# Sums of squared FFN tiles moved from GpSimd to VectorE, with reordered queues around them, in a Mamba block between two half FFNs

## The edit

VectorE adds the `gsq` tiles (three adds for the halves r = 0 and 2, two for r = 1 and 3), and GpSimd adds none; the last add of one half of an accumulated tile to the other is gone, so the sums take 8 or 16 small matmuls in each half. In the first FFN ScalarE writes `ghi`, by a copy with a scale, instead of VectorE, and `w_center` is made before the split of pair (0, 2). In the scan stage the taps of blocks 3 and 4 (first half) stand ahead of the dt chain on VectorE, and those of (0, 1) behind it. In the second FFN the norm of tokens 0 to 255 is listed before the last gate, the output product of the last tile takes the place of seven filler matmuls ahead of the hidden products, ScalarE squares `yg` before it copies `ygT`, and the projections are interleaved otherwise.

The parts for the correction path that no tile takes here, and the constant of the filler matmuls, are cut from the diff.

```diff
@@ -222,15 +222,11 @@
 
         def pooled(r):
 
-            return list(range(PAIRS if r >= 2 and r % 2 == 0 else PAIRS - 1))
-
-        def folded(r):
-
-            return r >= 2
+            return PAIRS - r % 2
 
         def acc_steps(r):
 
-            return sum(len(pooled(q)) - 1 + folded(q) for q in range(r))
+            return sum(pooled(q) - 1 for q in range(r))
 
         def since(eng, sem, value):
@@ -271,18 +267,6 @@
                 pool.wait_ge(s_var, u + 1)
                 nc.gpsimd.tensor_tensor(xrstd[:, u % 2, :], xvar[:, u % 2, :], neg_half[:, :], ALU.pow).then_inc(s_rstd, 1)
 
-            def squares(r, pairs):
-
-                acc = gsq[:, r % 2, 0, :]
-                for j in pairs:
-                    done = acc_steps(r) + j - 1
-                    pool.wait_ge(s_gsq, PAIRS * r + j + 1)
-                    since(pool, s_acc, done)
-                    nc.gpsimd.tensor_tensor(acc, acc, gsq[:, r % 2, j, :], ALU.add).then_inc(s_acc, 1)
-                if folded(r):
-                    pool.wait_ge(s_acc, acc_steps(r) + len(pairs))
-                    nc.gpsimd.tensor_tensor(acc[:, 0:HALF], acc[:, 0:HALF], acc[:, HALF:2 * HALF], ALU.add).then_inc(s_acc, 1)
-
             def ffn_scale(r):
 
                 pool.wait_ge(s_ep, 4 * r + 4)
@@ -306,11 +290,8 @@
 
             norm(0)
             norm(1)
-            squares(0, pooled(0)[1:])
-
-            squares(1, [1])
+
             ffn_scale(0)
-            squares(1, [2])
             norm(2)
             ffn_scale(1)
             norm(3)
@@ -341,8 +322,6 @@
             norm(4)
             rms_scale(TILES - 1)
             norm(5)
-            squares(2, pooled(2)[1:])
-            squares(3, pooled(3)[1:])
             ffn_scale(2)
             ffn_scale(3)
@@ -384,6 +362,11 @@
                 act.wait_ge(s_gelu, i + 1)
                 since(act, s_pj, r - 1)
                 nc.scalar.activation(gsq[:, r % 2, j, :], g[:, i % 3, :], ACT.Square).then_inc(s_gsq, 1)
+
+            def top(r, j):
+                i = r * PAIRS + j
+                act.wait_ge(s_gelu, i + 1)
+                nc.scalar.activation(pair_view(ghi, r, j), halves(g[:, i % 3, :]), ACT.Copy, scale=g_scale).then_inc(s_ghi, 1)
 
             def hidden(r):
                 for j in range(PAIRS):
@@ -416,22 +399,31 @@
                 nc.scalar.activation(w_proj_mag[:, rows, :], w_proj_raw[:, rows, :], ACT.Abs, accum_out=proj_abs[:, k:k + 1]).then_inc(s_abs2, 1)
             act.wait_ge(s_fcs, 6)
             gelu(0, 0)
+            top(0, 0)
             high(1)
             proj_sign(0)
             gelu(0, 1)
+            top(0, 1)
             proj_sign(1)
+            gelu(0, 2)
+            top(0, 2)
             square(0, 0)
-            for j in range(2, PAIRS):
-                gelu(0, j)
-                square(0, j - 1)
-            square(0, PAIRS - 1)
+            square(0, 1)
+            gelu(0, 3)
+            top(0, 3)
+            square(0, 2)
             gelu(1, 0)
+            top(1, 0)
+            square(0, 3)
+            gelu(1, 1)
+            top(1, 1)
             square(1, 0)
-            gelu(1, 1)
+            gelu(1, 2)
+            top(1, 2)
             square(1, 1)
-            gelu(1, 2)
+            gelu(1, 3)
+            top(1, 3)
             square(1, 2)
-            gelu(1, 3)
             square(1, 3)
 
             act.wait_ge(l_small, 16 * (len(SMALL) + 1))
@@ -542,16 +534,16 @@
                 if n >= 1:
                     turned(n - 1)
                     squared(n - 1)
+            squared(TILES - 1)
             turned(TILES - 1)
-            squared(TILES - 1)
             high(4)
             gelu(2, 0)
             gelu(2, 1)
             square(2, 0)
             gelu(2, 2)
+            high(5)
             square(2, 1)
             gelu(2, 3)
-            high(5)
             square(2, 2)
             gelu(3, 0)
             square(2, 3)
@@ -626,11 +618,19 @@
             def hidden(r, j):
 
                 i = r * PAIRS + j
-                dve.wait_ge(s_gelu, i + 1)
-                nc.vector.tensor_scalar(pair_view(ghi, r, j), halves(g[:, i % 3, :]), g_scale, None, ALU.mult).then_inc(s_ghi, 1)
+                if r >= 2:
+                    dve.wait_ge(s_gelu, i + 1)
+                    nc.vector.tensor_scalar(pair_view(ghi, r, j), halves(g[:, i % 3, :]), g_scale, None, ALU.mult).then_inc(s_ghi, 1)
                 dve.wait_ge(s_ghi, i + 1)
                 nc.vector.scalar_tensor_tensor(pair_view(glo, r, j), halves(g[:, i % 3, :]), g_scale, pair_view(ghi, r, j),
                                                ALU.mult, ALU.subtract).then_inc(s_glo, 1)
+
+            def squares(r, j):
+
+                acc, done = gsq[:, r % 2, 0, :], acc_steps(r) + j - 1
+                dve.wait_ge(s_gsq, PAIRS * r + j + 1)
+                since(dve, s_acc, done)
+                nc.vector.tensor_tensor(acc, acc, gsq[:, r % 2, j, :], ALU.add).then_inc(s_acc, 1)
 
             def moments(r):
@@ -706,20 +706,24 @@
                 nc.vector.scalar_tensor_tensor(flat(w_proj_tern)[:, rows], w_proj_mag.rearrange("p a b -> p (a b)")[:, rows], proj_s[:, 1:2],
                                                w_proj_sign[:, rows], ALU.is_gt, ALU.mult).then_inc(s_tern_proj, 1)
             hidden(0, 1)
-            hidden(0, 2)
 
             dve.wait_ge(s_tern_proj, 2)
             dve.wait_ge(s_colsum, 1)
             for b in range(0, KG, 2):
                 nc.vector.scalar_tensor_tensor(w_center[:, b:b + 2, 0:DM], w_proj_tern[:, b:b + 2, :], float(HID),
                                                ps_colsum.unsqueeze(1).to_broadcast([P, 2, DM]), ALU.mult, ALU.subtract).then_inc(s_center, 1)
+            hidden(0, 2)
             hidden(0, 3)
+            squares(0, 1)
             hidden(1, 0)
-
+            squares(0, 2)
             hidden(1, 1)
+            squares(0, 3)
             hidden(1, 2)
+            squares(1, 1)
             moments(0)
             hidden(1, 3)
+            squares(1, 2)
 
             added(0)
             stats(2)
@@ -745,6 +749,8 @@
             dve.wait_ge(l_small, 16 * (len(SMALL) + 1))
             taps(0, 0)
             taps(2, 0)
+            taps(3, 0)
+            taps(4, 0)
             dve.wait_ge(s_dte, 1)
             nc.vector.tensor_scalar(dt_one[:, :], dt_exp[:, :], 1.0, None, ALU.add).then_inc(s_one, 1)
             dve.wait_ge(s_one, 1)
@@ -769,8 +775,7 @@
             nc.vector.tensor_tensor(csm[:, :].rearrange("h (c t) -> h c t", t=Q), chunks,
                                     mid[:, :].unsqueeze(2).to_broadcast([P, CPH, Q]), ALU.subtract).then_inc(s_dtc, 1)
 
-            taps(3, 0)
-            taps(4, 0)
+            taps(0, 1)
             dve.wait_ge(s_exps, 3)
             nc.vector.tensor_tensor(shrink_dt[:, :], shrink[:, :], dt[:, :], ALU.mult).then_inc(s_sdt, 1)
             nc.vector.tensor_tensor(end_diag[:, :, :], end_exp[:, :].unsqueeze(2).to_broadcast([P, CPH, HEADS]),
@@ -778,7 +783,6 @@
             nc.vector.tensor_reduce(low[:, :], mid[:, :], axis=AX.X, op=ALU.min).then_inc(s_low, 1)
             dve.wait_ge(s_low, 1)
             nc.vector.tensor_scalar(beyond[:, :], low[:, :], -LIMIT, None, ALU.is_lt).then_inc(s_low, 1)
-            taps(0, 1)
             taps(5, 0)
             taps(2, 1)
             taps(3, 1)
@@ -854,24 +858,29 @@
                     mask(n + 1)
                 if n == TILES - 1:
                     stats(4)
+                    normed(4)
                 scanned(n)
                 gate(n)
-            normed(4)
             residual(TILES - 2)
             rest(4)
-            hidden(2, 0)
             residual(TILES - 1)
             stats(5)
+            hidden(2, 0)
+            normed(5)
             hidden(2, 1)
-            normed(5)
             hidden(2, 2)
+            squares(2, 1)
             rest(5)
             hidden(2, 3)
+            squares(2, 2)
             hidden(3, 0)
+            squares(2, 3)
             hidden(3, 1)
             hidden(3, 2)
             moments(2)
+            squares(3, 1)
             hidden(3, 3)
+            squares(3, 2)
             added(2)
             moments(3)
             added(3)
@@ -956,15 +967,15 @@
 
             def square_sums(r):
 
-                sums = [(j, b) for j in range(len(pooled(r)), PAIRS) for b in range(2)] + [(0, b) for b in range(2 - folded(r))]
+                sums = [(j, b) for j in [*range(pooled(r), PAIRS), 0] for b in range(2)]
                 pe.wait_ge(s_gsq, PAIRS * (r + 1))
                 for j, b in sums:
                     if (j, b) == (0, 0):
                         pe.wait_ge(s_acc, acc_steps(r + 1))
                     for e in range(HT):
-                        last = nc.tensor.matmul((ps_p, ps_q)[r % 2][:, e, SUMSQ:SUMSQ + 1], gsq[:, r % 2, j, b * HALF + e * P:b * HALF + (e + 1) * P],
-                                                ones_sb[:, 0:1], start=False, stop=((j, b) == sums[-1]), skip_group_check=True)
```

(26 more changed lines are left out.)

## The program it belongs to

```python
def bitlinear(x, w):                      # layer_norm eps 1e-6
    xn = layer_norm(x)                    # the clip of absmax_quant only rounds
    return einsum('bsd,od->bso', absmax_quant(xn), ternarize_weights(w))

def ffn(x, w_fc, w_proj):
    return bitlinear(gelu(bitlinear(x, w_fc), approximate=False), w_proj)

def attn(u):                              # per sample: 512 tokens of 256
    z, xBC, dt_raw = split(u @ in_proj_w.T, [512, 768, 64])
    xBC = silu(causal_conv(xBC, conv_w, 4 taps) + conv_b)
    x, B, C = split(xBC, [512, 128, 128])
    dt = softplus(dt_raw + dt_bias)
    y = chunked_scan(x in 64 heads of 8, dt, -exp(A_log), B, C) + x * D
    yg = y * silu(z)
    return (yg * rsqrt(mean(yg * yg) + 1e-5) * norm_weight) @ out_proj_w.T

x = x + 0.5 * ffn(layernorm(x), w_fc, w_proj)
x = x + attn(layernorm(x))
x = x + 0.5 * ffn(layernorm(x), w_fc, w_proj)      # x is (8, 512, 256) float32
```

## Baseline

| what | value |
|---|---|
| time, median of 3 runs | 142.48 us (140.76 to 143.61) |
| profiled execution, its time | 141.97 us |
| its span on the slowest core (3) | 140.2 us; the other cores 134.0 to 138.1 us |
| PE (TensorE) busy | 108.8 us, 78% |
| DVE (VectorE) busy | 96.3 us, 69% |
| ACT (ScalarE) busy | 63.4 us, 45% |
| POOL (GpSimd) busy | 37.9 us, 27% |
| chain of waits, shares of the span | PE 47%, DVE 29%, DMA 8%, issue 5%, ACT 5%, POOL 2% |
| first FFN, 18 to 46 us | PE 21.94, DVE 23.00, ACT 15.81, POOL 8.34 us busy; granted clock 0.94 |
| products and convolution, 46 to 79 us | PE 28.52, DVE 21.28, ACT 19.88, POOL 7.01 us busy; granted clock 0.84 |
| scan, 79 to 105 us | PE 24.68, DVE 21.86, ACT 7.55, POOL 7.24 us busy; granted clock 1.00 |
| second FFN, 118 to 130 us | PE 10.92, DVE 10.97, ACT 6.24, POOL 7.64 us busy; granted clock 0.86 |

### Its profile

One profiled execution on the slowest core, in us unless ns is written; L12 is line 12 of the kernel. 1 busy time (PEld: TensorE's weight loads), 2 busy tenths in 40 slices (PEclk: granted clock), 3 DMA queues, 4 the chain that ended last, 5 costly groups with the idle time before them and its releaser, 6 DMA issues.

```text
span 140.2 us, 1711 instructions; the slowest of 8 cores (134.0 to 140.2 us)
## 1 busy us (share of the span) xinstructions
PE 108.8 (78%) x558; PEld 70.7 (50%) x558; DVE 96.3 (69%) x205; ACT 63.4 (45%) x124; POOL 37.9 (27%) x53
## 2 busy tenths in 40 slices
PE   0666497369995997459999999898999895997900
PEld 0132375248994785247544424263464773776800
DVE  0402999999394662975498298968975479899740
ACT  3237689355911176705787921405034544382000
POOL 1200102530064231004103340230633023389320
PEclk9999999968999599955999999999999998699755
DMA  3989972000000000000000000000000000000022
GB/s 101 218 180 294 358 229 85 0 7 0 2 0 0 5 0 0 0 0 0 0 0 0 0 0 0 5 0 0 2 0 0 0 5 2 0 0 2 12 68 82
DMA packets 3580, 5.80 MB, mean 41 GB/s; under 512 B 1264, under 2 KB 2672, under 8 KB 3440
## 3 DMA queue, kind: packets, MB, share of 16 engines
q1 hardware_dynamic: 3280, 5.59, 13.8%
q10 hardware_dynamic: 288, 0.07, 0.2%
HBM read 5.13 MB, written 0.52 MB: 40 GB/s over the span
## 4 chain that ended last, share of the span: by engine, by line
PE 47%; DVE 29%; DMA 8%; issue 5%; ACT 5%; POOL 2%; SPq 1%; POOLq 0%; DVEq 0%; ACTq 0%
DMA x<-in_u 8%; DVE glo L632 5%; PE ps_p L991 4%; PE ps_c L1171 4%; DVE ghi L630 4%; PE ps_a L1066 3%; PE ps_p L1140 3%; PE ps_q L1147 3%; PE ps_q L1066 3%; PE ps_p L1080 3%; PE ps_a L1080 2%; PE ps_a L951 2%; DVE xn L617 2%; PE ps_a L953 2%; PE ps_q L991 2%
## 5 line engine op out<-in xcount | busy, mean ns | idle before, releaser
L951 PE MATMUL ps_a<-xhi,w_fc_tern 128*128 128x256 f16 x64 | 16.9, 300 | 4.1 <-DVE w_fc_tern L677 2.4
L281 POOL TENSOR_TENSOR gsq<-gsq 128x512 f32<-128x512 f32 x9 | 12.4, 1383 | 17.2 <-ACT gsq L386 16.9
L380 ACT ACTIVATE g<-ps_a,fc_s 128x512 f32<-128x512 f32 x16 | 11.0, 685 | 13.4 <-PE ps_a L953 11.2
L953 PE MATMUL ps_a<-xlo,w_fc_tern 128*128 128x256 f16 x64 | 16.9, 299 | 0.0
L632 DVE SCALAR_TENSOR_TENSOR glo<-g,fc_s,ghi 128x512 f16<-128x512 f32 x16 | 14.9, 930 | 0.6
L630 DVE TENSOR_SCALAR ghi<-g,fc_s 128x512 f16<-128x512 f32 x16 | 11.5, 720 | 2.5 <-ACT g L380 2.5
L601 DVE BATCH_NORM_STATS2 xstat<-x 128x6 f32<-128x256 f32 x12 | 4.5, 418 | 10.4 <-DMA x<-in_u 10.3
L991 PE MATMUL ps_p<-w_center,ghi 128*128 128x257 f16 x32 | 9.0, 310 | 3.3 <-DVE w_center L714 3.3
L951 PEld LDWEIGHTS ps_a<-xhi,w_fc_tern 128*128 128x128 f16 x64 | 7.0, 109 | 7.5 <-DVE xlo L624 4.3
L272 POOL TENSOR_TENSOR xrstd<-xvar,neg_half 128x2 f32<-128x2 f32 x6 | 4.6, 762 | 21.5 <-DVE xvar L609 21.5
L386 ACT ACTIVATE gsq<-g 128x512 f32<-128x512 f32 x16 | 9.8, 628 | 0.1
(11 more groups left out here) (172 smaller groups left out, 244.1 us busy)
## 6 DMA issues: line engine op xcount, KB each, us to landing
w_in_raw<-in_w_in SPq DMA_DIRECT2D x1, 1344.0 KB, 15.8
w_fc_raw<-in_w_fc SPq DMA_DIRECT2D x2, 512.0 KB, 6.7
w_proj_raw<-in_w_proj SPq DMA_DIRECT2D x2, 512.0 KB, 12.2
x<-in_u SPq DMA_DIRECT2D x2, 256.0 KB, 7.2
w_out_sb<-in_w_out SPq DMA_DIRECT2D x1, 512.0 KB, 6.6
out<-x SPq DMA_DIRECT2D x4, 128.0 KB, 2.7
spread_sb<-in_spread SPq DMA_DIRECT2D x1, 256.0 KB, 10.9
keep_sb<-in_chunk_keep SPq DMA_DIRECT2D x1, 128.0 KB, 11.8
```

Source lines behind the costliest of these rows:

```text
L281: nc.gpsimd.tensor_tensor(acc, acc, gsq[:, r % 2, j, :], ALU.add).then_inc(s_acc, 1)
L380: nc.scalar.activation(g[:, i % 3, :], ps_a[i % 2][:, :], ACT.Gelu, scale=fc_scale).then_inc(s_gelu, 1)
L951: nc.tensor.matmul(ps_a[i % 2][:, b * HALF:(b + 1) * HALF], w_fc_tern[:, k, cols], xhi[STAGE[u]][:, k, tok], start=(k == 0), stop=False)
L953: last = nc.tensor.matmul(ps_a[i % 2][:, b * HALF:(b + 1) * HALF], w_fc_tern[:, k, cols], xlo[STAGE[u]][:, k, tok], start=False, stop=(k = ...
```

## Expected

The prediction took VectorE's queue, or TensorE waiting for it, to set the end of three stretches. Minus 3 (first FFN), 5 (products) and 3 us (second FFN) made minus 11 of 142.5: 131.5 us likeliest, range 128 to 136.

## On the chip

New time over old: 0.9454, so faster.

The kernel after took 133.87 us (median of 4 runs, 133.29 to 143.15), the kernel before beside it 141.91 us (140.76 to 143.61). The ratio is 0.9454, with a 95% interval of 0.9365 to 0.9543: faster by about 8 us. Undisturbed runs are compared; the run at 143.15 us had one die at a lower clock and is left out of the ratio.

What follows compares the result with a forecast made beforehand.

Steps and rivals of the forecast that it cites:

- Products, minus 5 us: Products stretch: moved taps fill a 2.46 us VectorE gap; TensorE's idle and slow clock are worth over 6 us; minus 5.
- the limit behind them, VectorE's later taps: Products stretch: once TensorE's wait and slow clock are gone, VectorE's remaining taps bind, leaving minus 5 us of over 6.
- Second FFN, minus 3 us: Second FFN: 5.4 us of stretched operations, five adds give back 3.5, earlier norm hides more, norm costs 0.7; minus 3.
- the reordered norm of the last tokens: Second FFN: the earlier norm of the second half hides more; no size given.
- The feared outcome: Stretched operations are no contention; VectorE keeps them plus ten adds, about 7 us; about 147 us; chance of slower 0.02.
- The norm ahead of the last gate costs some 0.7 us: Norm listed before the scan's last gate: a cost of some 0.7 us, counted in the second FFN's minus 3 us.
- First FFN, minus 3 us: First FFN: without contention w_center starts about 3 us sooner; VectorE loses eight 0.48 us ghi, gains five 0.69 us adds.
- another outcome: First FFN, in the no-contention case of about 147 us: ScalarE binds with its eight copies; chance of slower 0.02.

## Review

### Why the prediction was right in the whole and wrong in two of its steps

**Main cause.** The kernel went from 141.9 to 133.9 us mainly because VectorE does the taps of convolution blocks 3 and 4 before the dt chain. TensorE had waited 3.57 us for them, to get their PSUM banks back, and then ran eight matmuls and a part of the next eight below full clock. That move alone, on the kernel before, gave 134.5 us against 141.75; all the rest of the change without it gave 139.3 against 141.2. So the taps bring 5.5 to 7.3 us by the two runs. The stretch of the products fell from 29.0 us to 23.4 between the kernel after with the taps put back and the kernel after. Of this some 3.9 us lie ahead of the waiting products, which is the wait, and 1.8 behind their start, which is the clock. Fillers in the old wait and nothing else took 1.7 us off the part behind it, and the kernel took 138.1 us. The Trainium skill, TensorE: Matmul & The Clock Gate, section What's actually happening, says that the throttled clock is the default and activity releases it; the filler run agrees, since work without a result kept the clock at the full level, with 1.89 us for eight matmuls where there had been 2.90.

**Predicted and measured time.** 131.5 us with 128 to 136 was forecast, and 133.9 came. Each step by itself:

- *Products, minus 5 us, for a wait of 3.57 us and the slow matmuls behind it:* right, if a little small: 5.6 us. The forecast read both the wait and the clock from the trace, and allowed more for the limit behind them, VectorE's later taps, than was taken back.
- *Second FFN, minus 3 us, because stretched operations are contention with GpSimd:* the mechanism was right, its sum was not. With only the adds moved, `xn` fell from 1.68 to 0.73 us and `glo` from 1.85 to 0.75, and the second FFN from 30.1 to 27.3 us. But the terms that the forecast priced (5.4 us of stretch, 3.5 us of adds, 0.7 us of norm) make minus 1.2; the other 1.8 us stood on the reordered norm of the last tokens, without a price, and the new order brought nothing that the stretch shows (27.4 us with the norm of tokens 0 to 255 put back behind the gate). What made up for it was TensorE's clock in the second FFN, an estimated 1.5 of the 2.8 us, a term that the forecast did not have: that is luck. In the kernel after only 0.9 us of it all is seen, for the reason in the next point. The feared outcome, slower by ten adds on VectorE with the stretch still there, did not come: the kernel with the adds alone took 138.4 us against 141.75. (Its price of 147 us is no sum of terms given either; 142.5 and the 7 us of adds are 149.5.)
- *The norm ahead of the last gate costs some 0.7 us:* this step failed. It was sized by the length of the norm itself, 0.73 us, and by nothing that the norm waits for. Its power on GpSimd stands in that queue behind the scale of tile 2, which needs ScalarE's square of the gated tile, and VectorE stood 2.70 us with the gate behind the norm. TensorE then stood 2.77 us, and its output product took 3.67 us in place of 1.99. With the norm put back behind the gate the kernel took 128.5 us, 5.3 us less than after; 2.5 us of it were the wait and 1.8 us the clock, which 13 fillers in TensorE's wait brought back by themselves (131.7 us).
- *First FFN, minus 3 us:* this step failed too; 0.9 us came. `w_center` did start sooner, 6.5 us behind the proj threshold in place of 9.0 (26.89 less 20.39, and 28.32 less 19.37), and 7.0 us with only the adds moved, so that most of it is the contention gone. What the forecast had wrong is that this would stay, since VectorE loses eight `ghi` and gains five adds. It counted the adds by length and not by place. TensorE cannot form the sums of the first half, nor project its last pair, before the third add, and that add stands in VectorE's queue behind two pairs of the second half. The lines of the kernel after, TensorE first, then VectorE and ScalarE:

```profile
33.98 1.02 PE L977 MATMUL ps_p<-ones_sb,gsq 128*128 128x1 f32 x8 [1.18 <-ACT gsq L364]
...
36.37 0.42 PE L1002 MATMUL ps_q<-w_center,ghi 128*128 128x257 f16 x1
...
33.15 0.69 DVE L633 TENSOR_TENSOR gsq<-gsq 128x512 f32<-128x512 f32 x1
...
29.61 0.61 ACT L364 ACTIVATE gsq<-g 128x512 f32<-128x512 f32 x1
```

The view puts TensorE's wait of 1.18 us down to ScalarE, because a square happened to end at 33.93 us. But the code waits for the fourth square, which had ended at 30.22, and for the third add, which ended at 33.83. On all eight cores the sums begin 0.15 us behind the end of that add, and so they do in the kernel with the adds alone, where the wait is 2.58 us and the view names VectorE. There was no such wait before. At full clock the sums of the first half begin 13.6 us behind the threshold, and 14.2 before: of the 2.2 us by which TensorE's first projection came sooner (7.6 against 9.8), 0.6 were left.

The clock is the other part. Where the matmuls of both halves ran at the full level the first FFN took 23.6 us after (two cores) and 24.7 before (four cores), 1.1 us less. On four cores after, the projections behind the wait ran at 0.42 us each in place of 0.27 for a time, and it took 24.5. On the last two the clock was low early in the stretch, and it took 24.6 and 24.8. ScalarE, which the forecast feared in another outcome, is not what TensorE waits for ahead of the sums; it held up VectorE once before `w_center`, by 0.76 us.

So the gain was forecast too large by 3 us (11 against 8.0), and the time too low by 2.4, as the forecast started from 142.5 us and not 141.9. By the table of stretches the first FFN fell 2.1 us short, and the scan and the second FFN together came to plus 1.6 us in place of minus 3. The products fell by 7.8 us in place of 5, of which some 2 us are the lower clock in which five cores of before began them. That the time stayed inside the range is owed in part to the products, which gave back some of what the other stretches lacked.

### What to carry to other kernels

Where two orders of an in-order queue are possible, first look for work that another engine waits for and whose inputs are ready, and put it into the queue's next gap, as the taps in front of a chain that was waiting for ScalarE anyway (5.5 to 7.3 us here). Before an operation is put ahead of a critical one, follow its own inputs through every queue, since it costs its wait and not its length: 0.73 us of norm cost 4.3 us. Work that moves to another engine is to be placed, and not only counted: five adds shorter than what they replaced still made TensorE wait 1.18 us. When a view names the engine that ended a wait, check it against what the code waits for. And a wait of TensorE has two prices, the idle time and the slower matmuls behind it; fillers in the wait tell them apart, read in the stretch behind the wait, as the whole time also holds clock that was lost elsewhere.

### What the runs showed of the hardware that was not expected

TensorE's clock stood at its lower level (1.2 in place of 2.4 GHz) behind waits as short as 1.18 us in the first FFN and 2.77 us at the last gate, but not on every core. All eight cores of the kernel after have both waits. Behind the first, four of them ran projections at 0.42 us and four did not; behind the second, seven had a slow output product and one did not. So the wait alone does not decide it, and what else does stays open. These are TensorE's rows of two cores of the kernel after, by stretch, with the granted clock behind the count:

```profile
36.00:39.00 3.00, 3.00 (x16) 0.51 0.00 0
...
30.00:36.00 6.00, 5.34 (x49) 1.00 0.02 5
36.00:39.00 3.00, 2.07 (x19) 1.00 0.00 0
```

The first is core 1, which took 24.5 us for its first FFN, the others core 3, which took 23.6 us. Core 3 is 3.3 us ahead at the proj threshold, so the matmuls that core 1 runs from 36 us on lie in its row from 30 to 36. A part of the difference between cores is of this kind, and a change of under 1 us in one stretch should not be read from one core.
